# Feed-forward on 19 packs, the first unit's squares by column, x in chunks of 128 rows

### What does this kernel compute?

```python
t = patches(concat([x] + four shifted x))        # 3840 features a patch
tn = (t - mean(t)) * rsqrt(var(t) + 1e-5) * ln_gamma + ln_beta
h = concat([cls_tok, tn @ W + b])                # 64 x 37 x 192
h = h + attention(layernorm(h))                  # softmax over axis -2
z = layernorm(h)
# routed layer: top-k positions get attention, the others a pooled mix
n = ln(z, g1, b1); scores = sigmoid(n @ Wr + br)
hid = z + where(picked, attn(n) @ Wo + bo, mix(n, scores) @ Wm + bm)
ffn = gelu(ln(hid, g2, b2) @ W1 + bf1) @ W2 + bf2   # 192 -> 768 -> 192
out = h + hid + ffn
```

### What was edited?

The feed-forward layers run on 19 packs too: groups (0,0,1), ODD and (2,0,2) are held back, and pieces of 16 rows of them go behind later groups. Their normalised columns are kept in z_held and copied behind by GpSimd; their part of the output's base is kept in base_held and moved by a transfer. The first unit's sums of squares come from its column-wise x, squared on ScalarE and multiplied on TensorE by the counts of copies (one column), so its row-wise x is not loaded. The 960 window features are cut into seven chunks of 128 rows and one of 64, with a row of zeros behind it. The column sums of the weights come from one more row of ones in the first pack, spread by one product. The beta products of two chunks go to ScalarE and VectorE (w_beta). Five products on zeros are placed in the prologue. The constants are loaded in two parts, and all five orders are written anew (the turns' orders are left out below).

```diff
 EXTRA = 16
-PP = GT + EXTRA
-CARRIED = {(2, 1, 2): 7, (3, 0, 2): 7, (3, 1, 2): 3}
+PP = GT + EXTRA + 1
+CARRIED = {(1, 1, 2): 3, (2, 1, 2): 7, (3, 1, 2): 7}
 PACKS = [key for key in ((i, u, g) for i in range(NT) for u in range(len(TILES[i])) for g in range(TILES[i][u])) if key not in CARRIED]
-ODD = (3, 1, 2)
+ODD = (1, 1, 2)
 CARRY = {PACKS[k]: (x, k - sum(list(CARRIED.values())[:x])) for k, x in
          enumerate([x for x, n in enumerate(CARRIED.values()) for _ in range(n)])}
+FF_PACKS = [key for key in ((i, u, g) for i in range(NT) for u in range(len(TILES[i])) for g in range(TILES[i][u]))
+            if key not in ((0, 0, 1), ODD, (2, 0, 2))]
+FF_CARRIED = {(0, 0, 1): range(1, 8), ODD: (8, 9, 16), (2, 0, 2): (10, 11, 12, 13, 14, 15, 17)}
+FF_CARRY = {FF_PACKS[k]: (x, part) for x, packs in enumerate(FF_CARRIED.values()) for part, k in enumerate(packs)}
+EP = GT + EXTRA
+FT = GROUPS * EP
+HELD = -(-GT // EXTRA) * EXTRA
...
+WARM = (5,)
+BETA_PE = (0, 1, 2, 3, 6, 7)
...
-KP = 120
-CH = WIN // KP
+KP = 128
+CH = -(-WIN // KP)
 WCOL = D + 1
 CLASSES = [(SH, C * (PS - 2) * (PS - 2)), (SH - 1, 4 * C * (PS - 2)), (SH - 2, 4 * C), (1, EDGE)]
 COPIES = [n for n, size in CLASSES for _ in range(size)]
 SLOTS = [max(COPIES[KP * j:KP * (j + 1)]) for j in range(CH)]
+ROWS = [min(KP, WIN - KP * j) for j in range(CH)]
+LAST = ROWS[CH - 1]
+KROWS = [n if n == KP else n + 1 for n in ROWS]
...
 PROLOGUE = """
-    start.0 attn.0 squares.0 patch.0 bias.0 patch.1
+    beta.0 start.0 beta.1 beta.2 start.1 columns.0 columns.1 start.2 columns.2 warm.0 start.3 columns.3 attn.0 beta.3
+    columns.4 start.4 columns.5 columns.6 start.5 start.6 start.7 beta.4 beta.5 bias.0
...
+            def ff(self, u):
+                return sum(v == u for v, _ in self.ff_packs)
+            def ff_carrying(self, u):
+                return [FF_CARRY[self.i, u, g] for g in range(self.ff(u)) if (self.i, u, g) in FF_CARRY]
+            def ff_tokens(self, u, g):
+                return GT + (min(EXTRA, GT - EXTRA * FF_CARRY[self.i, u, g][1]) if (self.i, u, g) in FF_CARRY else 0)
+            def ff_cols(self, u):
+                return EP * (self.ff(u) - 1) + (EP if (self.i, u, self.ff(u) - 1) in FF_CARRY else GT)
+            def held(self, u):
+                return list(FF_CARRIED).index((self.i, u, self.ff(u))) if self.ff(u) < self.n(u) else None
+            def ff_runs(self, u):
+                runs = []
+                for g, (x, part) in enumerate(self.ff_carrying(u)):
+                    if runs and runs[-1][1] == x:
+                        runs[-1][3] += 1
+                    else:
+                        runs.append([g, x, part, 1])
+                return runs
...
+            def load_first(j0, j1, name):
+                n = Tile(sp, 0).pn(0) * PP
+                whole, half_ = col_parts(0, n)
+                if j1 == CH:
+                    sp.dma_start(x_col[0][0:LAST, CH - 1, 0:n], half_).then_inc(s["d_x_half0"], 16)
+                    j1 = CH - 1
+                sp.dma_start(x_col[0][:, j0:j1, 0:n], whole[:, j0:j1]).then_inc(s[name], 16)
             load_weight(0)
+            load_first(0, CH // 2, "d_x_head")
             load_weight(1)
-            load_cols(0, 0)
-            for j in range(2, CH):
+            load_weight(2)
+            load_first(CH // 2, CH, "d_x_col0")
+            for j in range(3, CH):
                 load_weight(j)
-            load_rows(0, 0)
-            sp.dma_start(cst[:], A["cst"]).then_inc(s["d_cst"], 16)
+            sp.dma_start(cst[:, 0:SOON], A["cst"][:, 0:SOON]).then_inc(s["d_cst"], 16)
...
+            def scatter(t, u):
+                held = list(FF_CARRIED)
+                if t.i >= 2:
+                    sp.wait_ge(s[out_sem[t.i % 2]], sum(stored[t.i % 2:t.i:2]))
+                for g, (x, part) in enumerate(t.ff_carrying(u)):
+                    j, w, _ = held[x]
+                    Tile(sp, j).unit("base2", w)
+                    a, n = EXTRA * part, min(EXTRA, GT - EXTRA * part)
+                    sp.dma_start(base[t.i % 2][u][GT:GT + n, g, :], base_held[a:a + n, x, :]).then_inc(s[f"d_base{t.i % 2}{u}"], 16)
...
+                if t.ff_runs(u):
+                    t.before("gelu_done", u)
+                for p, y, part, c in t.ff_runs(u):
+                    j, w, _ = list(FF_CARRIED)[y]
+                    Tile(pool, j).unit("z2T_a", w)
+                    Tile(pool, j).unit("z2T_d", w)
+                    o = HELD * y + EXTRA * part
+                    g.tensor_copy(z2T[u][0:DH2].rearrange("p k (g t) -> p k g t", t=EP)[:, :, p:p + c, GT:],
+                                  z_held[:, :, o:o + c * EXTRA].rearrange("p k (g t) -> p k g t", t=EXTRA)).then_inc(s["z2T_x"], 1)
...
+            def columns(t, j):
+                act.wait_ge(s["d_x_head" if j < CH // 2 else "d_x_col0" if j < CH - 1 else "d_x_half0"], 16)
+                if j == CH - 1:
+                    act.wait_ge(s["zero_rows"], 4)
+                n, k = 2 * PP, KROWS[j]
+                a_.activation(x_sq[0:k, j, :], x_col[0][0:k, j, 0:n], ACT.Square).then_inc(s["sq_ready"], 1 if j < CH - 1 else US - j)
...
+            def beta_(t, j):
+                if j in BETA_PE:
+                    return
+                act.wait_ge(s["we_done"], j + 1)
+                for k in range(SLOTS[j]):
+                    copy(w_slot[j][k], w_slot[j][k], "wb_mul", 1, beta[j][k])
...
+                if (t.i, u) == (0, 0):
+                    return
...
+            def beta_(t, j):
+                if j not in BETA_PE:
+                    dve.wait_ge(s["wb_mul"], sum(n for i, n in enumerate(SLOTS[:j + 1]) if i not in BETA_PE))
+                    lo = sum(SLOTS[:j]) * D
+                    v.tensor_reduce(w_beta[:, j, :], late[0:KP, lo:lo + SLOTS[j] * D].rearrange("p (k d) -> p d k", k=SLOTS[j]),
+                                    AX_X, ALU.add).then_inc(s["wb_done"], 1)
...
+                if (t.i, u) == (0, 0):
+                    dve.wait_ge(s["xsq_mm"], 1)
+                    v.tensor_copy(m[:, 6, 0:n], ps[0:GT, 3:3 + n, 0]).then_inc(s["m_all"], US)
...
-            def start(tile, _):
-                spare_free(0, "raw_ev", tile.pack(0, 0))
-                spare_free(1, "raw_ev", tile.pack(0, 1))
-                for j in range(CH + 1):
-                    if j < CH:
-                        if j == 0:
-                            pe.wait_ge(s["d_gb"], 16)
-                        pe.wait_ge(s[f"d_w{j}"], 16)
-                        for k in range(SLOTS[j]):
-                            norms = t.matmul(bank(0, 1)[0:GT, 0:D], beta[j][k].broadcast_to((KP, GT)), w_slot[j][k],
-                                             start=(j == 0 and k == 0), stop=(j == CH - 1))
-                    if j == 0:
-                        pe.wait_ge(s["cnt_done"], 1)
-                        pe.wait_ge(s["d_x_col0"], 16)
-                        continue
-                    if SLOTS[j - 1] > 1:
-                        pe.wait_ge(s["we_done"], j)
-                    else:
-                        pe.wait_ge(s["we_a"], j)
-                    if j == CH:
-                        norms.then_inc(s["norms_mm"], 1)
-                    last = j == CH
-                    for g in range(2):
-                        mm = t.matmul(spare(g)[0:PP, 0:WCOL], x_col[0][:, j - 1, g * PP:(g + 1) * PP], w_eff[:, j - 1, :],
-                                      start=(j == 1), stop=last)
-                        if last:
-                            mm.then_inc(s["tok_mm"], tile.pgs(0, g))
-                    mm = t.matmul(bank(0, 0)[0:GT, 0:D], one.broadcast_to((KP, GT)), w_eff[:, j - 1, 0:D], start=(j == 1), stop=last)
+            def warm(tile, n):
+                if n == 0:
+                    pe.wait_ge(s["zeroed"], 1)
+                    pe.wait_ge(s["warm"], 1)
+                for _ in range(WARM[n]):
+                    t.matmul(bank(1, 2)[:, 0:D], zeros[:, 0:128], zeros[:], start=True, stop=True)
+            def columns(tile, j):
+                pe.wait_ge(s["sq_ready"], j + 1 if j < CH - 1 else US)
+                pe.wait_ge(s["cnt_done"], 1)
+                for g in range(2):
+                    last = t.matmul(bank(1, g)[0:PP, 0:1], x_sq[0:KROWS[j], j, g * PP:(g + 1) * PP], w_eff[0:KROWS[j], j, D:D + 1],
+                                    start=(j == 0), stop=(j == CH - 1))
+                if j == CH - 1:
+                    last.then_inc(s["xsq_mm"], 1)
+            def start(tile, j):
+                if j == 0:
+                    spare_free(0, "raw_ev", tile.pack(0, 0))
+                    spare_free(1, "raw_ev", tile.pack(0, 1))
+                    pe.wait_ge(s["cnt_done"], 1)
+                    pe.wait_ge(s["d_x_head"], 16)
+                if j == CH // 2:
+                    pe.wait_ge(s["d_x_col0"], 16)
+                if j == CH - 1:
+                    pe.wait_ge(s["d_x_half0"], 16)
+                    pe.wait_ge(s["zero_rows"], 4)
+                if SLOTS[j] > 1:
```

(119 more changed lines are left out.)

210 lines of the change are left out of this document (129 added, 81 removed).

### What does the profiler show before the change?

The page is one execution under the profiler, slowest core; times in us unless marked ns, Lnnn a source line. Parts: engine busy times, 40 slices in busy tenths (PEclk is TensorE's granted clock), DMA queues, the critical chain, the costliest instruction groups (busy, mean ns, idle before and its releaser), DMA issues. The chain is left out here.

```text
span 357.1 us, 6476 instructions
## 1 busy us (share of the span) xinstructions
PE 337.0 (94%) x1972; PEld 283.4 (79%) x1972; DVE 216.0 (60%) x780; ACT 173.6 (49%) x567; POOL 71.8 (20%) x80
## 2 busy tenths in 40 slices
PE   3699799998999999989999999999999999999996
PEld 3699668798888877989786867979688669988685
DVE  1451695668873664678964457688856566867101
ACT  2132423695467777354247774545243775631410
POOL 3000111222330114221331012421321122402200
PEclk9999999999999999999999999999999999999999
DMA  7999999848645000550410000000000000000001
GB/s 176 232 263 231 213 213 241 185 122 185 169 99 146 11 2 3 148 112 13 96 35 3 9 0 3 10 3 1 19 2 20 2 1 2 17 14 29 0 18 36
DMA packets 12913, 27.53 MB, mean 77 GB/s; under 512 B 951, under 2 KB 8621, under 8 KB 12519
## 3 DMA queue, kind: packets, MB, share of 16 engines
q1 hardware_dynamic: 12879, 27.12, 32.8%
HBM read 25.09 MB, written 1.82 MB: 75 GB/s over the span
## 5 line engine op out<-in xcount | busy, mean ns | idle before, releaser
L948 PE MATMUL ps<-w_eff,x_col 120*127 120x193 f32 x272 | 47.6, 328 | 0.1
L1115 PE MATMUL ps<-w,late 128*111 128x192 f32 x264 | 45.3, 326 | 0.0
L948 PEld LDWEIGHTS ps<-w_eff,x_col 120*127 120x127 f32 x272 | 44.4, 189 | 0.8 <-issue 0.4
L1115 PEld LDWEIGHTS ps<-w,late 128*111 128x111 f32 x264 | 42.7, 176 | 0.4
L498 ACT ACTIVATE x_row<-x_row 111x588 f32<-111x588 f32 (+1 forms) x88 | 34.0, 391 | 3.9 <-DMA x_row<-in_x_row_dram 3.9
L584 ACT ACTIVATE late<-ps 128x333 f32<-128x333 f32 (+1 forms) x48 | 20.2, 424 | 30.7 <-PE ps L1104 30.4
L1103 PE MATMUL ps<-z2T,w 97*128 97x333 f32 (+1 forms) x96 | 33.1, 426 | 0.3 <-DVE z2T L846 0.3
L1104 PE MATMUL ps<-z2T,w 96*128 96x333 f32 (+1 forms) x96 | 32.5, 420 | 0.0
L429 POOL TENSOR_TENSOR sc<-sc,cst 111x3 f32<-111x3 f32 (+1 forms) x16 | 13.1, 820 | 62.7 <-DVE sc L671 54.2
L888 PE MATMUL ps<-late,gb 120*111 120x192 f32 x68 | 15.9, 388 | 8.7 <-DMA late<-in_w_tok_dram 5.3
L441 POOL TENSOR_TENSOR sc<-sc,cst 111x6 f32<-111x6 f32 (+1 forms) x8 | 10.1, 1261 | 66.9 <-DVE sc L671 66.9
(11 more groups left out here) (139 smaller groups left out, 711.5 us busy)
## 6 DMA issues: line engine op xcount, KB each, us to landing
x_row<-in_x_row_dram SPq DMA_DIRECT2D x6, 1260.0 KB, 7.2
x_col<-in_x_col_dram SPq DMA_DIRECT2D x5, 952.5 KB, 8.7
x_col<-in_x_col_dram SPq DMA_DIRECT2D x3, 1428.8 KB, 22.7
late<-in_w_tok_dram SPq DMA_DIRECT2D x5, 450.0 KB, 11.2
out_dram<-base SPq DMA_DIRECT2D x21, 83.2 KB
x_row<-in_x_row_dram SPq DMA_DIRECT2D x2, 840.0 KB, 23.0
late<-in_w_tok_dram SPq DMA_DIRECT2D x2, 360.0 KB, 15.2
wz<-in_wz_dram SPq DMA_DIRECT2D x1, 673.8 KB, 19.8
```

Source lines behind the costliest of these rows:

```text
L948: last = t.matmul(spare(k)[0:PP, 0:WCOL], x_col[u][:, j, g * PP:(g + 1) * PP], w_eff[:, j, :], start=(j == 0), stop=(j == CH - 1))
L1115: last = t.matmul(spare(k)[0:GT, 0:D], gelu_t[u][:, m, g * GT:(g + 1) * GT], w2[:, m, :], start=(m == 0), stop=(m == FC - 1))
```

### How fast was the old version?

| what | before |
|---|---|
| time, median of 3 | 359.36 us (357.83 to 359.41) |
| profiled execution: time, span | 358.86 us, 357.1 us |
| TensorE busy (weight loads) | 337.0 us, 94% (283.4 us) |
| VectorE, ScalarE, GpSimd busy | 216.0, 173.6, 71.8 us |
| chain that ended last | TensorE 26%, VectorE 3%, issue 2% |
| granted TensorE clock | 1.00 over the whole span |
| loads and stores | 27.53 MB, nearly all loads |

### Faster or slower?

Change in run time: -3.7%.

The changed kernel takes 346.53 us, the median of four runs (344.18 to 349.62), against 359.14 us before (357.83 to 359.41): a ratio of 0.9634, 95% interval 0.9537 to 0.9731. The profiled execution (344.18 us, clock 1.00) has a span of 342.3 us against 357.1 us, 14.8 us less. TensorE's busy time fell from 337.0 to 326.7 us (10.3 us), so the time outside it fell from 20.1 to 15.6 us (4.5 us).

A forecast was written before the change was run, and what follows sets the result against it. TensorE was taken to bound the kernel after the first 18 us. From 359.4 us, 7.8 for the feed-forward layers and 3 net for the prologue came off, giving about 348.5 us, range 344 to 354.

The forecast's parts named there:

- TensorE bounds this kernel, work taken off it comes off the end nearly one for one: Whole kernel: TensorE is busy 87.78 of 90 us from 90 to 180 us, so savings there shorten the run almost fully.
- The feed-forward term: Feed-forward layers: "down" loses 36 instructions (264 to 228), 6.2 us, and "up" 2.5% of its columns, 1.6 us; together 7.8 us.
- The prologue's products: Prologue: beta products save 4.7 us and column sums 3.8 us, 32 instructions for squares by column add 5.5 us; net 3 us.
- The five warm products fall into time in which TensorE waits anyway: Prologue: the five products on zeros fill existing TensorE waits; no time was counted for them.
- A little of the early waiting should go, up to 2 us: Early waits: no row load heading the queue and x in two pieces save up to 2 us; new waits may cancel it.
- Chunks of 128 rows leave eight chunks, so the patch products keep their number: Patch products: with eight chunks remaining, their number and columns stay the same; no saving was counted.
- The squares by column delay the first unit: First unit: part of the slower case, where squares by column hold it up; no size of its own.
- The way to the other side: Slower case: new order and carried pieces leave TensorE waiting some 3 us in each of four tiles; near 363 us, chance 0.08.

### Why the prediction held, and which terms were off

The direction and the time were right: 346.5 us measured, 348.5 forecast, inside 344 to 354. That the two lie 2 us apart is in part luck. The forecast took 10.8 us off; at full clock the kernel gained 14.8 us, and two of four runs lost some 5 us of that at a mean clock of 0.985, for which the prediction had no term. Of the terms of the sum three were off, and partly cancel.

The main cause of the measured 14.8 us between the two spans is less time on TensorE's own path, in two parts of about the same size: a prologue that ends 6.7 us earlier (the third pack's products start at 25.52 instead of 32.24 us), and feed-forward layers with fewer instructions behind it (with them put back on 22 groups alone, the span grew from 342.3 to 347.6 us, so 5.3 us). The earlier end of the prologue is made up of 5.4 us of waiting and half rate that are gone, 0.55 us less of the first wait and 0.7 us of products. Of the remaining 2.8 us, 1.2 us is a wait for the attention weights at 38 us that is gone; the rest, within all five rewritten orders, was not taken apart.

- "TensorE bounds this kernel, work taken off it comes off the end nearly one for one": right. With the 22 groups back, TensorE's busy time grew by 5.5 us and the span by 5.3.
- The feed-forward term was mis-sized: 7.8 us forecast, 5.3 measured. "Up" was scaled by its columns (1.6 us), but its groups show 65.6 and 64.8 us, 0.8 us less. "Down" fell by 6.2 us between the two traces as forecast. With the 22 groups back the two layers take 6.5 us more from start to start, of which TensorE's other products give 1.0 us back; what makes these slower in the changed kernel is open.
- The prologue's products (fewer for beta and the column sums, more for the squares by column) were forecast to cost 3 us less. Priced by start to start in the timelines (0.16 us an instruction instead of the 0.23 and 0.27 read from stretched rows, 0.10 for a one-column one instead of 0.17) the count is 20 beta (3.3) and 14 column sums (2.3) less, 32 one-column products (3.2) and ten on zeros (1.7) more: about 0.7 us less. The beta rows of before had half-rate stretches in them, and the busy time of a pair of column sums (0.49 us) includes an end that overlaps the next product (0.33 us from start to start); their means were taken as prices.
- "The five warm products fall into time in which TensorE waits anyway": wrong in the main. Without them TensorE waited 0.55 us there instead of the 1.7 us that they take, and the one run at full clock had a span of 341.4 us, 0.9 us less.
- "A little of the early waiting should go, up to 2 us": the step that was off most. TensorE's second wait in the first 18 us, 3.4 us, went, and with it the second stretch at half rate (ten beta products in 3.3 us from start to start against 1.7, four of x in 1.3 against 0.65), 5.4 us together, net of the half rate that is left in the changed kernel. The reason given, x in two pieces, fits the wait: with the new orders and x in two pieces it is gone at 120 rows too.
- "Chunks of 128 rows leave eight chunks, so the patch products keep their number": true, and it stopped there. What the chunk size changed is the load: from 6 to 16 us 372 GB/s landed instead of 222, at the same busy share of the DMA engines (1.05 and 1.07). With 120-row chunks put back alone it was 241 GB/s, and the span 346.8 us in its one run at full clock, 4.5 us more; the prediction had put this at nothing. The Trainium skill, in "SBUF — State Buffer", section "The DMA setup-cost knee", advises 128 partitions for DMA-bound transfers; the two pairs of kernels agree, by 372 against 241 and 344 against 222 GB/s.
- Chunk size and orders do not add up singly. 128-row chunks alone in the kernel before loaded at 344 GB/s and brought the third pack 3.4 us forward, yet the kernel gained only 0.6% (357.07 against 358.95 us): in the profiled run the lead was spent at a granted clock of 0.63 between 36 and 45 us, where the same product took 3.25 instead of 1.71 us. The new orders with 120-row chunks put the third pack at 31.59 us, 0.65 us ahead of before; both together 6.7 us. That the new orders spare the changed kernel that fall is what its profile shows (1.00 from 27 to 54 us), not something that was tried by itself.
- "The squares by column delay the first unit": they do by about 1.5 us, the time by which the prologue shortened without them. But going back to row-wise squares made the kernel 11 us longer, and leaving them by column and moving only the next tile's row load back made it at least 6 us longer. Their worth is that the row buffer is free: ScalarE works in a written order, and a late load at its head (4.4 and 7.2 us) blocked the copies that TensorE needed (3.6 and 6.4 us); about half of the 11 us was lost at half rate behind that wait. The prediction took the missing load for bytes only. These 6 to 11 us are no part of the 14.8: the kernel before took its squares by row, ScalarE waited 3.9 us in all for row loads there, and no wait of TensorE for ScalarE was longer than 0.9 us. They are what the new orders would have lost with a late row load.
- The way to the other side, new waits of 3 us a tile, did not come: from 90 to 270 us TensorE was busy 178.3 of 180 us against 176.0 before. The largest hole left between the prologue and TensorE's last product is at 80 to 88 us (5.58 of 8 us busy). The two longer runs, at a mean clock of 0.985, were not profiled; in the variant without the products on zeros the profiled run has that mean clock, and its clock falls right behind this hole, to 0.59, 0.50 and 0.63 over 12 us. That the changed kernel loses its 5 us there too is likely, not shown.

### What carries over to other kernels?

Size the partition dimension of the loads that bind a prologue to all 128 rows even if the number of products stays the same, and order the pieces so that no product waits for more of a load than it reads. A transfer that is needed late can still sit on the path if its buffer is freed late and an engine with a written order meets it at the head of its queue: look at what a freed buffer allows, not only at the bytes saved. A lead won early can be lost again where the engine opens a gap behind it and its clock falls; compare the granted clock of each stretch before crediting a saving.

### What did the runs show of the hardware?

- Loads into 120 rows and into 128 rows keep the DMA engines equally busy (a share of 1.01 to 1.07 from 6 to 16 us) but land 222 to 241 against 344 to 372 GB/s, over four kernels. The packets themselves take longer: those of 2 KB and more (3.7 to 3.8 KB in the mean) took 249 and 269 ns in the mean with 120 rows, 149 and 164 ns with 128. The Trainium skill's "DMA: Bandwidth & Descriptors", section "Why a DMA increments its semaphore by 16 and not by 1", has the number of engines of a transfer follow from the divisors of its row count, by which, as an estimate, 120 rows would use 15 of 16; the measured ratio, 0.65 in either pair (222 to 344, 241 to 372), is much lower, so that alone does not account for it, and the cause stays open.
- TensorE's clock has the two levels 1.00 and 0.50 of 2.4 GHz (2.4 and 1.2 GHz), and what lies between them is the mean of a stretch. It fell at gaps of this kernel: in a wait of 6.4 us (45.1 to 51.5 us) it went to 0.50 and stayed there to 64 us; with waits of 1.33 and 0.59 us in another kernel it was 0.63 from 36 to 45 us. The kernel before had waits of 1.20, 0.25 and 0.59 us in the same place and stayed at 1.00, so the rows do not say what decides it. The Trainium skill's "TensorE: Matmul & The Clock Gate", Part 1, describes the same two levels; products of twice the time (3.25 against 1.71 us) agree.
- The granted clock of the profile reads 1.00 over the first 9 us, while the first ten beta products there take 3.51 us, about twice what ten later ones take (1.85 us). In the kernel before, the same holds from 12 to 16 us, behind its second wait. In these stretches the durations tell more than that column.
